# Dense products of a convolution block: the moving operand's high and low parts interleaved, read with a step of 4 bytes

**Trace summary.** One profiled execution on the slowest core, in us unless ns is written; L12 is line 12 of the kernel. 1 busy time (PEld: TensorE's weight loads), 2 busy tenths in 40 slices (PEclk: granted clock), 3 DMA queues, 4 the chain that ended last, 5 costly groups with the idle time before them and its releaser, 6 DMA issues.

```text
span 1698.9 us, 31581 instructions
## 1 busy us (share of the span) xinstructions
PE 1636.0 (96%) x13193; PEld 1130.4 (67%) x13193; DVE 1519.8 (89%) x2429; ACT 886.1 (52%) x958; POOL 175.6 (10%) x177
## 2 busy tenths in 40 slices
PE   4999999999989999999999999999999999999997
PEld 4999999999975555555555555555555555555554
DVE  7887888899889999999999999999999999999984
ACT  4666876677765444444444444454444444444432
POOL 1433333335320000000000000000000000000000
PEclk9999999999999999999999999999999999999999
DMA  9999999999764554544554454454454455454433
GB/s 238 250 298 297 317 297 293 306 304 281 214 221 165 201 192 154 198 166 154 187 209 161 177 187 153 170 204 183 162 201 155 154 200 202 154 188 176 153 142 124
DMA packets 133313, 347.68 MB, mean 205 GB/s; under 512 B 24731, under 2 KB 91315, under 8 KB 133171
## 3 DMA queue, kind: packets, MB, share of 16 engines
q1 hardware_dynamic: 133170, 345.67, 61.7%
HBM read 242.60 MB, written 103.04 MB: 203 GB/s over the span
## 4 chain that ended last, share of the span: by engine, by line
PE 87%; DMA 5%; DVE 4%; ACT 1%; issue 1%; SPq 1%; POOL 0%; DVEq 0%; ACTq 0%
PE pair L1173 34%; PE bank L1173 34%; PE bank L547 11%; PE pair L525 8%; DMA depthwise_out<-high 4%; DVE high L772 1%; ACT high L622 1%; DMA low<-in_x 1%; SPq L375 0%; DVE bn L727 0%; DVE high L1310 0%; POOL mid L334 0%; PE bank L502 0%; ACT low L670 0%; PE bank L507 0%
## 5 line engine op out<-in xcount | busy, mean ns | idle before, releaser
L1173 PE MATMUL bank<-high,low 128*128 128x392 f16 x3456 | 592.9, 331 | 6.9 <-issue 3.9
L1173 PE MATMUL pair<-high,low 128*128 128x392 f16 x3456 | 591.2, 331 | 5.3 <-issue 4.2
L1173 PEld LDWEIGHTS bank<-high,low 128*128 128x128 f16 x3456 | 335.5, 97 | 256.3 <-issue 14.3
L1173 PEld LDWEIGHTS pair<-high,low 128*128 128x128 f16 x3456 | 335.0, 97 | 253.9 <-issue 11.5
L547 PE MATMUL bank<-high 120*128 120x168 f16 (+3 forms) x4608 | 307.1, 220 | 13.1 <-issue 6.1
L547 PEld LDWEIGHTS bank<-high 120*128 120x128 f16 (+1 forms) x4608 | 301.3, 98 | 16.8 <-issue 6.6
L1223 ACT ACTIVATE high<-high,bias,scale 128x1568 f32<-128x1568 f32 x63 | 106.8, 1695 | 387.1 <-DVE high L1354 387.1
L772 DVE TENSOR_TENSOR high<-pair,high 120x1024 f16<-120x1024 f32 x192 | 234.2, 1220 | 44.4 <-ACT high L622 43.5
L622 ACT CAST high<-pair 120x1024 f16<-120x1024 f32 x192 | 194.1, 1011 | 96.6 <-PE pair L525 96.4
L525 PE MATMUL pair<-perm,mid 128*120 128x128 f32 (+1 forms) x1536 | 210.1, 281 | 13.0 <-DVE high L772 10.0
L1188 ACT CAST high<-high 128x1218 f16<-128x1218 f32 x128 | 154.6, 1207 | 77.5 <-DVE high L1303 53.0
(11 more groups left out here) (121 smaller groups left out, 1064.1 us busy)
## 6 DMA issues: line engine op xcount, KB each, us to landing
low<-in_x SPq DMA_DIRECT2D x64, 784.0 KB, 15.7
depthwise_out<-high SPq DMA_DIRECT2D x32, 1568.0 KB, 14.1
high<-depthwise_out SPq DMA_DIRECT2D x64, 784.0 KB, 7.2
high<-in_x SPq DMA_DIRECT2D x64, 784.0 KB, 8.6
out<-high SPq DMA_DIRECT2D x63, 784.0 KB, 3.9
high<-band_vectors SPq DMA_DIRECT2D x64, 450.0 KB, 10.3
low<-in_x SPq DMA_DIRECT2D x16, 1624.0 KB, 7.8
mid<-in_x SPq DMA_DIRECT2D x16, 1624.0 KB, 7.8
```

Of the source, the lines that this page charges most:

```text
L1173: last = nc.tensor.matmul(acc, wt[k][:, zw, ci, dx, c * P:(c + 1) * P], U[h][:, zx, ci, k, :, dx:dx + W], start=(n == 0), stop=(n == 9 * C ...
```

**Timings so far.**

| | us |
|---|---|
| median of 3 runs (lowest, highest) | 1706.42 (1701.96, 1706.93) |
| the profiled execution's own time | 1700.74 |
| its span | 1698.9 |
| TensorE matmuls busy | 1636.0 (96%) |
| VectorE busy | 1519.8 (89%) |
| ScalarE busy | 886.1 (52%) |

**Computes.**

```python
def conv_block(x, w3, g1, b1, m1, v1, w1, g2, b2, m2, v2, dw7, dwk, g3, b3, m3, v3):
    rep = silu(bn(conv(x, w3, 1), g1, b1, m1, v1) + bn(conv(x, w1, 0), g2, b2, m2, v2))
    y = rep + conv(x, dw7, 3, groups=256) + conv(x, dwk, 3, groups=256)
    return silu(bn(y, g3, b3, m3, v3))

out = x + conv_block(group_norm(x, 32), ...)
```

**Patch.** In the scratch memory of the second stage, the tile `U` changes its order of axes: the axis of the two parts (0 high, 1 low) goes from outermost to innermost. A row of 58 high values and the row of 58 low values become one row of 58 pairs. The writers (ScalarE for the high part, VectorE for the low part) write, and the matmuls and VectorE's subtraction read, every second float16 element. Sizes, the number and order of the instructions, the values and the waits stay.

```diff
-    place(U, [2, CT, KW, QUADS, WPAD], F16)
+    place(U, [CT, KW, QUADS, WPAD, 2], F16)
...
-    place(U, [2, CT, KW, QUADS, WPAD], F16)
+    place(U, [CT, KW, QUADS, WPAD, 2], F16)
...
                                     last = nc.tensor.matmul(
                                         acc, wt[k][:, zw, ci, dx, c * P:(c + 1) * P],
-                                        U[h][:, zx, ci, k, :, dx:dx + W],
+                                        U[h][:, ci, k, :, dx:dx + W, zx],
...
-            nc.scalar.copy(U[h][:, 0, c, ks].rearrange("p k y x -> p (k y x)"),
+            nc.scalar.copy(U[h][:, c, ks].rearrange("p k y x z -> p (k y x) z")[:, :, 0],
                            Uf[c][:, ks].rearrange("p k y x -> p (k y x)")).then_inc(u_high[c], 1)
...
-            high, low = (U[h][:, z, c, ks].rearrange("p k y x -> p (k y x)") for z in range(2))
+            high, low = (U[h][:, c, ks].rearrange("p k y x z -> p (k y x) z")[:, :, z] for z in range(2))
```

**After the run.** The edit cost 4.2% of the run time.

| | before | after |
|---|---|---|
| median, us (lowest, highest) | 1706.68 (1701.96, 1711.1) | 1777.38 (1774.54, 1782.77) |
| span of the profiled execution, us | 1698.9 | 1776.1 |
| ratio to before | | 1.0416, 95% interval 1.0388 to 1.0445 |

The change made the kernel 4.2% slower, 70.7 us between the medians of 4 runs each. The forecast was no change, 1706 us.

What follows compares the result with a forecast made beforehand. The prediction took TensorE's stream of columns to bound the second stage. Its sum was 1706.4 + 6912 x 0 (matmuls) + 0 = 1706 us, range 1698 to 1716 us.

Steps and rivals of the forecast that it cites:

- TensorE's stream bounds the second stage: Second stage: TensorE busy 397.12 of 400 us, so only a matmul's pitch or an engine outgrowing its slack moves the time.
- the stepped read keeps up at one column a cycle: Moving operand of the dense matmuls: pitch stays at 169.9 ns, adding 6912 x 0 us.
- the strongest way to slower: Moving read: fixed bytes per cycle, half skipped; up to 163 ns more a matmul, 1129 us in all; slower had chance 0.28.
- the float16 subtraction and the cast lose nothing with a step: VectorE's subtraction (1420 ns) and ScalarE's cast (1207 ns), 1218 elements each: a step should add 0 us.
- The slack argued from VectorE's waits: VectorE waits 59.7 us for TensorE over 49 tiles: 1.2 us a tile, 0.6 us for each of two subtractions.

**Why the prediction was wrong.**

The prediction had four steps.

**That TensorE's stream bounds the second stage and that only its pitch, or an engine that outgrows its slack, can move the time: right.** A dense matmul came every 169.9 ns before and every 180.0 ns after, at full granted clock, and no instruction was added.

**That the stepped read keeps up at one column a cycle, so the pitch stays and 6912 matmuls add nothing: wrong, and this is the step that failed.** The cost was put at nothing although no row of before showed such a read. With the read alone stepped and all writes packed, the kernel took 1769.28 us against 1703.12 us, 3.8% of the 4.2% lost. The main cause of the slowdown is that the moving read with a step of 4 bytes takes longer than its columns. Take a partition's memory in aligned stretches of 16 bytes. In kernels whose matmuls read 392 columns in other forms, touching from 98 to 392 stretches, a stretch cost 1.75 to 1.80 ns, whether it held one needed value or several: columns 16, 24 and 32 bytes apart all took 684 to 702 ns a matmul. Counting from the addresses, the packed operand of this kernel (7 rows of 56 columns) touches 51 or 52 stretches, an estimate of 51.3 x 1.75 to 1.80 = 90 to 92 ns, hidden behind the 163.3 ns that the prediction took for 392 columns. Interleaved it touches 101 or 102, an estimate of 101.7 x 1.75 to 1.80 = 178 to 183 ns, and the same form measured 179.4 ns beside 168.3 ns packed. So 11.1 ns a matmul came out from behind the columns, an estimate of 6912 x 11.1 = 77 us, and the two traces have 77.7 us more of dense matmul time, of which 6.8 us were idle time before. With the writes alone stepped, the matmuls' records stayed at 331 ns, so the writes did not hold TensorE up. The price per stretch is measured; that the hardware fetches 16 bytes at a time is inferred from it.

**That the strongest way to slower was a fixed number of bytes per cycle, up to 163 ns a matmul and 2835 us in all: the kind of mechanism was right, its size was off.** It took the packed read to be at the memory's limit already. By the estimate above, the packed read used only about 90 of its 163 ns, so doubling its memory passed the columns by a tenth, not by the whole. Nothing in the rows of before could give that reserve, since a hidden cost leaves no mark; but they could not give "no reserve" or "enough reserve" either, and the forecast set a narrow range of 1698 to 1716 us on the second. Nor did the price go by TensorE's cycles: columns 24 bytes apart cost 1.75 ns a stretch at half the granted clock, columns 6 bytes apart 1.77 ns at the full one.

The Trainium skill, "Advanced Engine Details and Errata", section "SBUF Cachelines", says that SBUF has 16-byte lines, that at least two hits on a line are needed to absorb the access latency, and that later accesses to the same line run at full performance. The 16 bytes agree with the runs. By the two hits, a step of 8 bytes would have been free; at 8 bytes a matmul took 355.0 ns against 168.3 ns packed, and at 4 bytes, with four hits, 179.4 ns. The measurement decides: at about 1.77 ns a stretch against 163.3/392 = 0.417 ns a column, an estimate is that a float16 operand needs more than four columns from each stretch.

**That the float16 subtraction and the cast lose nothing with a step: wrong, and off the path for nearly all of it.** The cast went from 1207 to 1602 ns and the subtraction from 1420 to 1584 ns. The reasoning was that neither gained from lying packed, since the subtraction took as long an element as an addition all in float32 (1.17 and 1.14 ns) and the cast 0.99 ns; both were slower with a step all the same. With both writes (and the subtraction's input) stepped and the matmul read packed, the kernel took 1711.73 us against 1703.12 us, 0.4%. The slack argued from VectorE's waits, 0.6 us a subtraction, was more than the 0.16 us that it grew; where the 0.4% arose was not isolated.

**What to carry to other kernels.**

Before a moving operand is laid out with a step, count the 16-byte stretches that a matmul touches and multiply by the 1.77 ns that this chip took for one, with one core at work; it costs time as soon as that passes the columns' own time, and for float16 a step of 4 bytes already does (179.4 against 168.3 ns). Interleaving two values that are read in separate matmuls doubles the memory that each read covers, so planes are the better layout here. Where an engine's time covers two things at once, a profile shows only the longer: a change to the hidden one needs a measurement of its own, and a range that admits both outcomes.

**What the runs showed that was not expected.**

- The price per stretch did not follow TensorE's clock. In the kernel with steps up to 16 bytes, the windows view of the 18 matmuls with a step of 16 bytes shows a mean granted clock of 0.68, between its two levels of 1.2 and 2.4 GHz, and that of the 18 with a step of 6 bytes the full 2.4 GHz; they took 1.75 and, over 151 stretches, 1.77 ns a stretch. The second line is of the packed matmuls right behind the step of 16 bytes. The last is from the kernel with steps up to 32 bytes, its 18 matmuls with a step of 24 bytes: a granted clock of 0.50, the lower level throughout, and again 1.75 ns a stretch.

```profile
1502.50:1514.80 12.30, 12.30 (x19) 2.21 (x18) 6.08 (x8) 0.00 (x0) 0.00 (x0) 0.68 0.53 190
1514.88:1519.05 4.17, 4.17 (x19) 2.09 (x18) 0.56 (x1) 0.00 (x0) 0.00 (x0) 0.72 0.02 9
1525.42:1530.20 4.78, 4.78 (x19) 1.81 (x18) 4.45 (x9) 0.80 (x1) 0.00 (x0) 1.00 0.00 0
```

```profile
2029.90:2042.22 12.32, 12.32 (x20) 2.25 (x18) 0.00 (x0) 3.18 (x3) 0.00 (x0) 0.50 0.01 1
```

- TensorE was recorded as in work throughout all these stretches, but its granted clock had fallen in and behind the ones where a matmul took 684 to 702 ns. The packed matmuls behind the step of 16 bytes, 28 rows of 14 columns, took 233 ns each at a mean granted clock of 0.72. Over the whole run the mean was 0.875 and 0.756 in the two kernels with such reads, 0.995 before and after the change. Nothing here varies the slow reads alone, so that they brought the lower clock is the likely reading and not shown.
- The stepped layout costs ScalarE more than VectorE: 395 ns more for 1218 elements in the cast, 164 ns more in the subtraction, whose float16 input was stepped as well.
